# Attention outputs of two neighbouring items side by side in one PSUM bank

## The edit

Two neighbouring items (n even, then n odd) share `o_bank`. The even item's value matmul takes 18 columns of weights instead of 9, the head before its own and its own, and writes 18 rows; the odd item's then writes its 9 rows over the first half. The copy, the turn, the reciprocal and the multiply run after the odd item only, for both. The two items of a pair change places, so that the weight slice is contiguous, and the rows of the output projections are put in the order that `ON` now has. Before the value tiles stands a pad of 9 columns.

```diff
+def group(n):
+    return n % G ^ 1
...
-        V = sb("V", [PT, B, NT, H, D + 1])
...
+        VW = sb("VW", [PT, (D + 1) * (1 + B * NT * H)])
...
+        V = VW[:, D + 1:].rearrange("p (b t h d) -> p b t h d", b=B, t=NT, h=H)
...
             def value_of(n, h, t):
-                it, head = sample(n), n % G * G + h
+                it, head, wide = sample(n), group(n) * G + h, (1 - n % 2) * (D + 1)
                 if att(n)["kind"] == CROSS:
-                    return VC[:, att(n)["kc"], it, head, :]
-                return V[:, it, t, head, :]
+                    i, v = (att(n)["kc"] * B + it) * H + head, VCW
+                else:
+                    i, v = (it * NT + t) * H + head, VW
+                return v[:, (i + 1) * (D + 1) - wide:(i + 2) * (D + 1)]
...
             def pv(n, kt):
...
-                    since(pe, ot_copied, n)
+                    since(pe, ot_copied, n // 2)
...
-                        mm = pe.matmul(o_bank[32 * h:32 * h + D + 1, w], value_of(n, h, t if kind == WINDOW else kt),
+                        mm = pe.matmul(o_bank[32 * h:32 * h + (D + 1) * (2 - n % 2), w],
+                                       value_of(n, h, t if kind == WINDOW else kt),
...
             def turn_out(n):
-                pe.wait_ge(ot_copied, n + 1)
+                pe.wait_ge(ot_copied, n // 2 + 1)
...
             (tensor engine's slot)
-                if half and r == 3 and 0 <= n < N and not full(n):
+                if half and r == 3 and 0 <= n < N and not full(n) and n % 2:
                     turn_out(n)
-                if half and r == 1 and full(n - 1):
+                if half and r == 1 and full(n - 1) and n % 2 == 0:
                     turn_out(n - 1)
...
             def copy_out(n):
...
-                if n >= 2:
-                    act.wait_ge(d_filled, D_OF["out", n - 2] + 1)
-                act.activation(OTS[:, n % 2, :], o_bank[:, :], ACT.Copy).then_inc(ot_copied, 1)
+                if n >= 4:
+                    act.wait_ge(d_filled, D_OF["out", n - 4] + 1)
+                act.activation(OTS[:, n // 2 % 2, :], o_bank[:, :], ACT.Copy).then_inc(ot_copied, 1)
...
             def norm(n):
...
-                dve.reciprocal(RC[:, n % 2, :, :], ps[:, :, :, D]).then_inc(o_inverted, 1)
-                dve.wait_ge(o_inverted, n + 1)
+                dve.reciprocal(RC[:, n // 2 % 2, :, :, :], ps[:, :, :, :, D]).then_inc(o_inverted, 1)
+                dve.wait_ge(o_inverted, n // 2 + 1)
...
-                dve.tensor_tensor(o, ps[:, :, :, 0:D],
-                                  RC[:, n % 2, :, :][:, :, :, None].broadcast_to([PT, NT, G, D]), ALU.mult
-                                  ).then_inc(d_drained, 1)
+                mm = dve.tensor_tensor(o, ps[:, :, :, :, 0:D],
+                                       RC[:, n // 2 % 2, :, :, :][:, :, :, :, None].broadcast_to([PT, NT, G, 2, D]),
+                                       ALU.mult)
+                mm.then_inc(d_drained, 1)
...
-                sp.dma_start(QS[:, n % NQ, :, :], q_scr[s, :, u].rearrange("p e d s t -> (e d s) p t")
+                sp.dma_start(QS[:, n % NQ, :, :], q_scr[s, :, group(n)].rearrange("p e d s t -> (e d s) p t")
...
+        if name in OUTPUTS:
+            w = w.reshape(2, 2, G, D, C).transpose(0, 2, 1, 3, 4).reshape(C, C)
```

More of the change, by code:

```diff
@@ L304, in build @@
         UT = sb("UT", [PT, NT, L])
-        V = sb("V", [PT, B, NT, H, D + 1])
-        VC = sb("VC", [LC, len(CONTEXT), B, H, D + 1])
+        VW = sb("VW", [PT, (D + 1) * (1 + B * NT * H)])
+        VCW = sb("VCW", [LC, (D + 1) * (1 + len(CONTEXT) * B * H)])
+        V = VW[:, D + 1:].rearrange("p (b t h d) -> p b t h d", b=B, t=NT, h=H)
+        VC = VCW[:, D + 1:].rearrange("p (l b h d) -> p l b h d", l=len(CONTEXT), b=B, h=H)
         OTS = sb("OTS", [PT, 2, L])
@@ L328, in build @@
         MINUS = sb("MINUS", [PT, E2, PT], bf16)
-        RC = sb("RC", [PT, 2, NT, G])
+        RC = sb("RC", [PT, 2, NT, G, 2])
         STAT = sb("STAT", [PT, NT, 6])
@@ L434, in key_of @@
                 rows = slice(e * HALF64, e * HALF64 + HALF64)
-                it, u = sample(n), n % G
+                it, u = sample(n), group(n)
                 if att(n)["kind"] == CROSS:
@@ L562, in turn_out @@
                 for qt in range(NT):
-                    mm = pe.transpose(d_bank[i % 3][:, qt * PT:qt * PT + PT], OTS[:, n % 2, qt * PT:qt * PT + PT],
+                    mm = pe.transpose(d_bank[i % 3][:, qt * PT:qt * PT + PT], OTS[:, n // 2 % 2, qt * PT:qt * PT + PT],
                                       IDF[:, :])
@@ L832, in copy_out @@
                 act.wait_ge(pv_done, U0[n] + att(n)["KT"])
-                if n >= 2:
-                    act.wait_ge(d_filled, D_OF["out", n - 2] + 1)
-                act.activation(OTS[:, n % 2, :], o_bank[:, :], ACT.Copy).then_inc(ot_copied, 1)
+                if n >= 4:
+                    act.wait_ge(d_filled, D_OF["out", n - 4] + 1)
+                act.activation(OTS[:, n // 2 % 2, :], o_bank[:, :], ACT.Copy).then_inc(ot_copied, 1)
             def slot(n, r, half):
-                if r == 0 and half == 0 and full(n - 1):
+                if r == 0 and half == 0 and full(n - 1) and n % 2 == 0:
                     copy_out(n - 1)
@@ L844, in slot @@
                     copy_max(m)
-                if half and r == 1 and 0 <= n < N and not full(n):
+                if half and r == 1 and 0 <= n < N and not full(n) and n % 2:
                     copy_out(n)
@@ L1101, in norm @@
                 dve.wait_ge(d_filled, i + 1)
-                ps = d_bank[i % 3][:, :].rearrange("p (t h d) -> p t h d", t=NT, h=G)
-                dve.reciprocal(RC[:, n % 2, :, :], ps[:, :, :, D]).then_inc(o_inverted, 1)
-                dve.wait_ge(o_inverted, n + 1)
-                b, g = sample(n), n % G
-                o = ON[:, b, :, g * G * D:(g + 1) * G * D].rearrange("p t (h d) -> p t h d", d=D)
-                dve.tensor_tensor(o, ps[:, :, :, 0:D],
-                                  RC[:, n % 2, :, :][:, :, :, None].broadcast_to([PT, NT, G, D]), ALU.mult
-                                  ).then_inc(d_drained, 1)
+                ps = d_bank[i % 3][:, :].rearrange("p (t h x) -> p t h x", t=NT, h=G)[:, :, :, 0:2 * (D + 1)
+                                                                                       ].rearrange("p t h (j d) -> p t h j d", j=2)
+                dve.reciprocal(RC[:, n // 2 % 2, :, :, :], ps[:, :, :, :, D]).then_inc(o_inverted, 1)
+                dve.wait_ge(o_inverted, n // 2 + 1)
+                b, g = sample(n), n % G // 2
+                o = ON[:, b, :, g * 2 * G * D:(g + 1) * 2 * G * D].rearrange("p t (h j d) -> p t h j d", j=2, d=D)
+                mm = dve.tensor_tensor(o, ps[:, :, :, :, 0:D],
+                                       RC[:, n // 2 % 2, :, :, :][:, :, :, :, None].broadcast_to([PT, NT, G, 2, D]),
+                                       ALU.mult)
+                mm.then_inc(d_drained, 1)
             def slot(n, r, half):
@@ L1378, in _ @@
             fill(BRAW[:, :], 0.0)
-            fill(V[:, :, :, :, :], 1.0)
+            fill(VW[:, :], 1.0)
             fill(MP[:, :, :, :], 0.0)
             fill(ONES[:, :], 1.0)
-            fill(VC[:, :, :, :, :], 1.0)
+            fill(VCW[:, :], 1.0)
             fill(HALF[:, :], -0.5)
@@ L1501, in load @@
                     scr = kw_scr if kind == WINDOW else k_scr
-                    sp.dma_start(KS[:, n % NQ, :, :], scr[s, :, u].rearrange("p e d s t -> (e d s) p t")
+                    sp.dma_start(KS[:, n % NQ, :, :], scr[s, :, group(n)].rearrange("p e d s t -> (e d s) p t")
                                  ).then_inc(loaded[n % NQ], 16)
@@ L1600 @@
           "L2_xcond_bkv": 1, "L3_xcond_qkv_b": 2, "L3_xcond_q_b": 1, "L3_xcond_kv_b": 1}
+OUTPUTS = [ph["post"][0] for ph in PHASES if "post" in ph]
 def bits(x):
```

## The program it belongs to

```python
s = jnp.einsum('bqhd,bkhd->bhqk', q, k) / np.sqrt(HD)   # masked, or cut to the 16 largest, in some
a = jax.nn.softmax(s, axis=-1)
o = jnp.einsum('bhqk,bkhd->bqhd', a, v).reshape(B, L, C)
x = x + gate * (o @ out_W + out_b)
```

## Where the time went without the edit

| | before |
|---|---|
| time, median of three runs (lowest to highest) | 1197.24 us (1188.9 to 1197.35) |
| the profiled execution's own time / its span | 1196.76 us / 1195.0 us |
| TensorE matmuls busy | 1023.5 us (86%) |
| TensorE weight loads busy | 462.5 us (39%) |
| VectorE busy | 912.5 us (76%) |
| ScalarE busy | 747.8 us (63%) |
| GpSimd busy | 187.1 us (16%) |

### One profiled run, no edit

One profiled execution on the slowest core, in us unless ns is written; L12 is line 12 of the kernel. 1 busy time (PEld: TensorE's weight loads), 2 busy tenths in 40 slices (PEclk: granted clock), 3 DMA queues, 4 the chain that ended last, 5 costly groups with the idle time before them and its releaser, 6 DMA issues.

```text
span 1195.0 us, 24482 instructions
## 1 busy us (share of the span) xinstructions
PE 1023.5 (86%) x8244; PEld 462.5 (39%) x8244; DVE 912.5 (76%) x3563; ACT 747.8 (63%) x1364; POOL 187.1 (16%) x380
## 2 busy tenths in 40 slices
PE   4989999999989989866677777998899999889996
PEld 2433333323344566533334434554322222224543
DVE  4888897887356678699999998666789989856532
ACT  1166667776868888632323344668569788787772
POOL 2000010000011112133333333111000000011100
PEclk9689999999989999977658687999879999999997
DMA  5735422130221344501010010213322121112100
GB/s 153 235 86 154 133 72 79 53 109 19 72 72 50 123 155 130 163 16 63 28 45 19 1 63 2 83 63 125 107 92 85 56 80 38 64 62 81 45 10 18
DMA packets 83958, 92.72 MB, mean 78 GB/s; under 512 B 5820, under 2 KB 73595, under 8 KB 83707
## 3 DMA queue, kind: packets, MB, share of 16 engines
q1 hardware_dynamic: 83547, 90.64, 24.5%
q10 hardware_dynamic: 288, 0.52, 0.3%
HBM read 55.94 MB, written 38.19 MB: 79 GB/s over the span
## 4 chain that ended last, share of the span: by engine, by line
PE 51%; DVE 33%; ACT 8%; issue 5%; POOL 1%; DMA 1%; POOLq 0%; SPq 0%; DVEq 0%; ACTq 0%
PE o_bank L553 11%; PE d_bank L457 7%; DVE V L1049 5%; DVE TK L1085 4%; DVE TK L1080 4%; PE a_bank L515 4%; ACT P L820 3%; PE a_bank L506 3%; DVE V L1070 3%; PE d_bank L678 3%; PE d_bank L563 3%; DVE V8B L1075 3%; DVE XN L1152 3%; DVE STAT L1139 2%; PE a_bank L656 2%
## 5 line engine op out<-in xcount | busy, mean ns | idle before, releaser
L820 ACT ACTIVATE P<-a_bank 128x512 f32<-128x512 f32 (+1 forms) x832 | 446.2, 599 | 264.7 <-PE a_bank L531 91.1
L1046 DVE CUSTOM_DVE_ANT_0 JUNK<-d_bank,SHARE 128x512 bf16<-128x512 f32 x256 | 163.3, 685 | 27.1 <-PE d_bank L457 21.1
L457 PE MATMUL d_bank<-KS,QS 64*128 64x512 bf16 x512 | 151.2, 409 | 26.2 <-DVE V L1049 16.3
L1049 DVE TENSOR_REDUCE V<-d_bank 128x1 f32<-128x512 f32 x256 | 159.7, 681 | 15.2 <-PE d_bank L457 14.7
L553 PE MATMUL o_bank<-P,V 128*9 128x512 f32 (+1 forms) x1536 | 153.5, 496 | 0.2 <-ACT OTS L835 0.2
L1409 POOL CAST MP<-V 128x16 bf16<-128x16 f32 x112 | 32.7, 292 | 671.7 <-DVE V L1046 217.4
L1055 DVE TENSOR_REDUCE V<-d_bank 128x4 f32<-128x308 f32 x192 | 82.3, 470 | 56.9 <-PE d_bank L466 56.6
L506 PE MATMUL a_bank<-QS,KS 64*128 64x512 bf16 x512 | 121.9, 385 | 3.2 <-ACT P L820 2.6
L466 PE MATMUL d_bank<-KC,QS 64*128 64x77 bf16 x1024 | 58.8, 209 | 54.4 <-DVE TK L1080 39.5
L457 PEld LDWEIGHTS d_bank<-KS,QS 64*128 64x128 bf16 x512 | 36.2, 94 | 170.2 <-DVE V L1049 70.4
L466 PEld LDWEIGHTS d_bank<-KC,QS 64*128 64x128 bf16 x1024 | 36.0, 101 | 131.8 <-issue 70.2
(11 more groups left out here) (158 smaller groups left out, 1717.0 us busy)
## 6 DMA issues: line engine op xcount, KB each, us to landing
QS<-q_scr SPq DMA_DIRECT2D x112, 256.0 KB, 3.3
q_scr<-PARTS SPq DMA_DIRECT2D x28, 384.0 KB, 2.4
KS<-k_scr SPq DMA_DIRECT2D x32, 256.0 KB, 3.8
q_scr<-PARTS SPq DMA_DIRECT2D x28, 256.0 KB, 3.0
KS<-kw_scr SPq DMA_DIRECT2D x16, 256.0 KB, 4.3
q_scr<-PARTS SPq DMA_DIRECT2D x28, 128.0 KB, 3.1
k_scr<-PARTS SPq DMA_DIRECT2D x8, 384.0 KB, 3.2
W<-in_wts SPq DMA_DIRECT2D x8, 320.0 KB, 5.7
```

The source lines that it names most:

```text
L457: mm = pe.matmul(o[:, :], query_of(n, h)[:, qt * PT:qt * PT + PT], key_of(n, h), start=True, stop=True)
L820: act.activation(P[0:KP, i % 2, h, :], a_bank[t % 4][0:KP, :], ACT_EXP, scale=SCALE).then_inc(a_drained, 1)
L1046: mm = dve.tensor_tensor_reduce(JUNK[:, c % 2, :], ps[:, :], MASKN[:, qt, :], 1.0, LOW, ALU.add, ALU.max, o)
L1049: mm = dve.tensor_reduce(o, ps[:, :], AX.X, ALU.max)
```

## On the chip

New time over old: 0.9883, so faster.

| | before | after |
|---|---|---|
| time, median (lowest to highest) | 1193.07 us (1188.14 to 1197.35, 4 runs) | 1178.87 us (1178.52 to 1180.48, 4 runs) |
| ratio to before, 95% interval | | 0.9883 [0.9852, 0.9914] |
| profiled execution's own time / its span | 1196.76 / 1195.0 us | 1178.95 / 1177.2 us |
| TensorE matmuls busy | 1023.5 us | 994.3 us |
| TensorE weight loads busy | 462.5 us | 439.4 us |

The kernel is 1.2% faster, about 14 us. Timed again later beside other runs it took 1179.69 us against 1193.02 us, ratio 0.9862 [0.9816, 0.9908].

A forecast was written before the change was run, and what follows sets the result against it. The prediction took TensorE and VectorE to bound the kernel in turns, with 51% and 33% of the chain of waits. Its terms summed as 18 + 5 + 7 - 4 = 26 us saved, giving 1171 us, range 1154 to 1188.

The forecast's parts named there:

- Turns, 18 us directly and 5 more where both engines are nearly full: TensorE's 448 turns, 74.5 us busy, are halved: 18 us gained on the path, 5 of the other 19 us elsewhere.
- VectorE, 22 us saved, 7 of them on the path, 4 lost to the longer norm: One reciprocal and multiply a pair, 0.69 us against 1.08; 7 us gained on the path, 4 lost holding the ring's bank longer.
- Copies, nothing: ScalarE loses 56 of 112 copies, counted as nothing because their line is not among those of the chain of waits.
- Wider weights, the rival that would have made it slower: Loading 18 weight columns for half of 2,048 value matmul records costs 58 us, ending about 1229 us; chance 0.05 for slower.

## Looking back

### Why the prediction was right, and where a size was off

**Main cause.** The kernel went from 1193.07 to 1178.87 us chiefly because TensorE no longer turns the even items' outputs: with the turns alone put back the kernel took 1191.3 us (through the ring of banks, with 8.5 us of short reciprocals on VectorE) or 1194.0 us (in one piece, with nothing on VectorE), 12 to 15 us more than the changed kernel. As far as the runs tell, the gain stayed at 14 us for two reasons. The norm (the reciprocal and the multiply that follow a turn) became longer, and at the end of a sample TensorE waits for it: 12.4 us in all, against 7.9 before. And TensorE's granted clock fell, from a median of 0.915 to 0.9045; at one clock the gain is about 21 us, by an estimate from a fit through 143 timed runs (7.1 us for each 0.01 of clock).

The direction, the cause and the time (1171 us forecast, range 1154 to 1188) were right; the gain was forecast at 26 us and measured at 14. There is some luck in the time: the forecast started from 1197.24 us, the median of three runs, 4 us above the median of four. Term by term:

- *Turns, 18 us directly and 5 more where both engines are nearly full.* The mechanism held, and at one clock the size did too: the two runs with the turns put back cost an estimated 16 and 18 us there. The chain of waits alone shows less, 19.8 us of turns in place of 33.6, since of the turns that stay more stand on it (34 pieces for 56 pairs, against 57 for 112 items). The 5 us more do not show.
- *VectorE, 22 us saved, 7 of them on the path, 4 lost to the longer norm.* Here the size was off. The work saved was 17 us, as a reciprocal of 32 columns takes 0.352 us and not 0.27. And its share of the path is not one third everywhere: 8.4 us of norm put back at the first pair of each sample cost 2.7 us, at the second pair 8.4 us. An estimate by these two rates: at the 28 ends of samples the change made the norm 0.24 us longer, 6.7 us lost in full; elsewhere 84 x 0.538 us became 28 x 0.776 us, 23.5 us less, of which about a third, 7.5 us, counts. The net is about 1 us where the forecast had 3; with the rates at one clock (1 and 8 us for 8.4) it is a loss of some 4 us. The loss was named, but as a bank held longer; what the traces show is TensorE waiting for the norm before it turns the sample's outputs, 7.9 us before, 12.4 after.
- *Copies, nothing.* With the copies and their waits put back the kernel took 1183.42 us, 4.2 us more, an interval that overlaps the changed kernel's. That run had a lower clock, a median of 0.899, and at one clock the copies come to an estimated 1 us. Within its error that is the nothing that was forecast.
- *The clock, which the sum left out.* The difference between 21 us at one clock and 14 us between the medians is about 7 us, the largest single miss. Kernels with all the turns had a median clock of 0.9105 to 0.915, kernels without the even items' turns 0.899 to 0.9045, so it is the turns' removal that the lower clock goes with. In which stretch it fell is not shown: the one profiled execution of before had 0.907, as low as any of its runs on record.
- *Wider weights, the rival that would have made it slower.* It did not come. A load of 18 columns took 100 ns and one of 9 columns 91 ns, and value matmuls were busy for 228.6 us in all before and 229.3 us after. The Trainium skill, "TensorE: Matmul & The Clock Gate", section "LDWEIGHTS (loading the stationary operand)", gives a load a time that grows with its columns alone, by which 9 more would be an estimated 7.5 ns; this trace agrees on that step, with its 9 ns, but not on the whole load, which the same rule would put at an estimated 7.5 ns for 9 columns.

At one clock the parts add up to an estimated 13 to 20 us (turns 16 to 18, copies 1, norms from 4 lost to 1 gained), where the two kernels differ by 21. Each of the prices is uncertain by about 4 us, so this bears the account out and does not prove every term. With turns and norms both put back the kernel took 1203.6 us, 24.4 us more than the changed kernel, which fits prices that add and not engines that hide each other. It is 9 us slower than the kernel before, which normalised the last item of a sample by itself and had none of that run's 8.4 us of short reciprocals.

That the lengthened norm at the end of a sample costs the 6.7 us is argued from the run that lengthened it further; TensorE's wait there grew by 4.5 us. A kernel that pairs all items but normalises the last pair in the old order was not tried.

### What to carry to other kernels

Batching two small steps into one saves their total but makes the last one before a consumer longer. Find that place in the chain of waits first: there the length of one step counted nearly in full here, and elsewhere a third of the sum or less. An engine's share of the chain is an average over both kinds of place and prices neither.

Compare runs at one granted clock as well as by their medians. Here a kernel with less TensorE work was also granted a lower clock, and a third of the saving (7 of 21 us, an estimate) went with it.

### What the runs showed of the hardware

- A reciprocal on VectorE costs by column: 154 ns for 1 column, 247 for 16, 352 for 32, some 6.4 ns each. The multiply went from 291 ns for 128 columns to 424 for 256, 1.04 ns each. The Trainium skill, "VectorE: DVE Perf Modes", section "Walkthrough: the 8-slice pipeline in each mode", says that the reciprocal is an iterative divide with a repeat count of 8. It gives no time per element; a slope of 6 times the multiply's goes with a repeated step but does not show that count.
- TensorE's value matmuls took hardly longer for twice the rows written: 619 ns mean for 18 weight columns and 595 for 9 over 128 partitions, 623 and 673 over 77; with the turns put back through the ring 599 and 595, 670 and 667.
- The granted TensorE clock fell as TensorE's work was taken out: medians of 0.915 over 62 runs before and 0.9045 over 8 after, and within each kernel the runs at a lower clock were longer. In the changed kernel's profile the clock was 0.98 from 292.0 to 397.2 us, where TensorE was busy for 94.73 of 105.2 us, and 0.70 from 500.9 to 718.5 us, where it was busy for 144.75 of 217.6 us.
